# Attention exponentials: one ScalarE instruction per 512 columns instead of one per 1024

**Trace summary.** The page is one execution under the profiler, slowest core; times in us unless marked ns, Lnnn a source line. Parts: engine busy times, 40 slices in busy tenths (PEclk is TensorE's granted clock), DMA queues, the critical chain, the costliest instruction groups (busy, mean ns, idle before and its releaser), DMA issues.

```text
span 6743.4 us, 67878 instructions; the slowest of 8 cores (6682.4 to 6743.4 us)
## 1 busy us (share of the span) xinstructions
PE 5415.7 (80%) x24636; PEld 2302.7 (34%) x24976; DVE 1903.7 (28%) x3867; ACT 1452.6 (22%) x1942; POOL 8.8 (0%) x20
## 2 busy tenths in 40 slices
PE   3566666666666666999999998999989999989996
PEld 1222223122222212344444443444444444434343
DVE  2434150524325151122222222222222222222223
ACT  3131313132231313311211220221121121121120
POOL 0000000000000000000000000000000000000000
PEclk9656565565656555999999999999999998999898
DMA  2000000000000001334444444443444443444445
GB/s 80 7 1 7 1 7 4 4 7 1 7 1 7 1 4 38 111 124 144 134 141 147 131 142 133 143 148 128 142 146 131 147 125 120 142 135 139 127 134 175
DMA packets 162582, 583.52 MB, mean 87 GB/s; under 512 B 18754, under 2 KB 18882, under 8 KB 162258
## 3 DMA queue, kind: packets, MB, share of 16 engines
q1 hardware_dynamic: 159954, 570.76, 26.7%
q0 software_dynamic: 2304, 8.39, 0.3%
HBM read 570.69 MB, written 8.39 MB: 86 GB/s over the span
## 4 chain that ended last, share of the span: by engine, by line
PE 64%; DMA 12%; issue 9%; DVE 9%; ACT 6%; DVEq 0%; SPq 0%; ACTq 0%; another core or an unknown queue 0%; POOL 0%; POOLq 0%
PE pg L212 63%; DMA stg<-w 10%; ACT attnT L225 5%; DVE mqparts L452 3%; DVE w2bf L205 1%; DVE aot L536 1%; DVE mqbf L463 1%; DVE cols L460 1%; DMA y<-outsb 1%; DVE cols L533 1%; DVE w1bf L205 1%; PE pg L473 1%; DVEq L89 0%; PE pg L218 0%; DVE ysc L690 0%
## 5 line engine op out<-in xcount | busy, mean ns | idle before, releaser
L212 PE MATMUL pg<-xnT,w1bf 128*128 128x512 bf16 x8024 | 1849.8, 391 | 203.5 <-DVE w1bf L205 192.5
L212 PE MATMUL pg<-h_sb,w2bf 128*128 128x512 bf16 x8032 | 1811.2, 386 | 37.0 <-DVE ysc L690 27.9
L212 PEld LDWEIGHTS pg<-xnT,w1bf 128*128 128x128 bf16 x8192 | 818.2, 100 | 1234.3 <-issue 358.7
L212 PEld LDWEIGHTS pg<-h_sb,w2bf 128*128 128x128 bf16 x8192 | 810.5, 99 | 1035.2 <-issue 191.1
L225 ACT ACTIVATE h_sb<-pg,b1r_sb 128x512 bf16<-128x512 f32 x1024 | 703.6, 687 | 1343.4 <-PE pg L212 1300.3
L205 DVE CAST w1bf<-stg 128x1024 bf16<-128x1024 f32 x512 | 355.1, 694 | 1437.1 <-DMA stg<-w 1437.1
L212 PE MATMUL pg<-qh,kh 65*128 65x512 bf16 x1024 | 514.8, 611 | 272.4 <-ACT attnT L225 263.2
L452 DVE TENSOR_REDUCE mqparts<-pg 128x1 f32<-128x512 f32 x1024 | 623.7, 680 | 259.5 <-PE pg L212 259.5
L205 DVE CAST w2bf<-stg 128x1024 bf16<-128x1024 f32 x512 | 355.3, 694 | 986.6 <-DMA stg<-w 986.5
L225 ACT ACTIVATE attnT<-pg 128x1024 bf16<-128x1024 f32 x512 | 496.2, 1021 | 619.0 <-PE pg L212 619.0
L212 PE MATMUL pg<-kh,qh 64*128 64x512 bf16 x1024 | 488.7, 595 | 18.1 <-ACT kh L225 7.4
(11 more groups left out here) (66 smaller groups left out, 912.5 us busy)
## 6 DMA issues: line engine op xcount, KB each, us to landing
stg<-w SPq DMA_DIRECT2D x1024, 512.0 KB, 4.0
xring<-x SPq DMA_DIRECT2D x32, 512.0 KB, 4.4
stg<-wqk SPq DMA_DIRECT2D x32, 256.0 KB, 2.8
y<-outsb POOLq DMA_DIRECT2D x16, 512.0 KB, 5.3
stg<-wv SPq DMA_DIRECT2D x8, 512.0 KB, 4.7
stg<-proj SPq DMA_DIRECT2D x8, 512.0 KB, 3.8
b1r_sb<-b1r SPq DMA_DIRECT2D x1, 128.0 KB
ident_sb<-ident SPq DMA_DIRECT2D x1, 32.0 KB
```

The lines of the kernel that those rows point to most:

```text
L212: e.matmul(o, l, r, start=s, stop=t),
```

**Starting point.**

| what | value |
|---|---|
| time, median of 2 runs (lowest, highest) | 6851.38 us (6762.1, 6940.67) |
| the profiled execution's own time | 6744.95 us |
| its span, slowest core (fastest core) | 6743.4 us (6682.4 us) |
| TensorE busy | 5415.7 us, 80% |
| VectorE busy | 1903.7 us, 28% |
| ScalarE busy | 1452.6 us, 22% |
| exponentials into attnT, 512 instructions | 496.2 us busy, 1021 ns each |
| idle time of ScalarE ahead of them, until a matmul | 619.0 us |
| score matmuls of the second pass, 1024 instructions | 272.4 us idle ahead of them, 263.2 us of it until an exponential |

**Computes.**

```python
xn = _layernorm(x)
# attention, 16 heads of 64, 2048 positions
scores = jnp.einsum('bhqe,bhke->bhqk', q, k) * scale
attn = jax.nn.softmax(scores, axis=-1)
out = jnp.einsum('bhqk,bhke->bhqe', attn, v)
out = out @ proj_w.T + proj_b
# experts: top 2 of 8 gates weigh dense expert outputs
h = jax.nn.gelu(jnp.einsum('btd,edf->ebtf', xn, w1) + b1)
y = jnp.einsum('ebtf,efd->ebtd', h, w2) + b2
moe = jnp.einsum('ebtd,bte->btd', y, comb)
x = x + out + moe
```

**Change tried.** Before, an exponential follows every second key tile of a head and covers both halves of the page, 1024 columns; it waits for both matmuls and frees both halves. After, an exponential follows every key tile and covers 512 columns, one half; it waits for the one matmul and frees that half alone. There are 1024 exponentials instead of 512, over the same number of elements.

```diff
         for qc in range(NQC):
             exp_toks = [[], []]
-            tkp = [[], []]
             for kt in range(16):
                 for h01 in range(2):
                     b_ = 2 * ring + h01
...
                     aug_free[b_] = tk
-                    tkp[h01].append(tk)
-                    if kt % 2 == 1:
-                        ev = act(tkp[h01][-2:],
-                                 attnT[h01][:, (kt - 1) * QC:(kt + 1) * QC],
-                                 pg[page][:, :], AF.Exp,
-                                 scale=1.0 / 8.0)
-                        pread(page, 0, ev)
-                        pread(page, 1, ev)
-                        exp_toks[h01].append(ev)
+                    ev = act([tk],
+                             attnT[h01][:, kt * QC:(kt + 1) * QC],
+                             half(page, hh)[:, 0:QC], AF.Exp,
+                             scale=1.0 / 8.0)
+                    pread(page, hh, ev)
+                    exp_toks[h01].append(ev)
```

**Outcome.** Faster: a run takes 4.9% less time than it did.

The changed kernel takes 6434.29 us (median of 11 runs, lowest 6414.15) against 6786.9 us before (median of 10, lowest 6695.81). In some executions of either kernel the cores of one die show a lower granted clock and take longer (in one run of the changed kernel 0.79 and 6621.7 us, against 0.83 and 6422.2 us on the other die), so the ratio is taken over the undisturbed runs alone. It is 0.9513 with a 95% interval of 0.9464 to 0.9562: faster. From lowest run to lowest run the change is worth 281.7 us (6695.81 less 6414.15), 4.2%, a ratio of 0.958 that lies just above the interval, and that is the size to be explained.

A forecast was written before the change was run, and what follows sets the result against it. Alternating TensorE and ScalarE bound the second score pass, 256 rounds of 3.19 us; afterwards the busier engine sets 2.0 to 2.2 us. From 6762 us less about 285 came 6477 us, range 6380 to 6590.

The forecast's parts named there:

- The diagnosis of the idle gap: Second score pass: exponentials need and hold both page halves, so ScalarE idles 1.25 us of each 3.19 us round.
- The loop of one half: Second score pass: matmul and hand-over 0.68 us, exponential 0.60, return 0.14; 1.4 us, covered by four halves in rotation.
- ScalarE as the next limit: Second score pass after the change: the busier engine sets the round, 2.0 to 2.2 us; TensorE needs 1.72.
- its pitch: ScalarE's spacing of 512-column exponentials in the second score pass, estimated at 0.50 to 0.55 us.
- The fixed time of 0.2 us for each added instruction: Second score pass: 512 added instructions cost about 0.2 us of fixed time each, filling part of the gap.
- The gain: Second score pass: 1.0 to 1.19 us saved in each of 256 rounds, 255 to 305 us, about 285 taken.
- The base: Whole kernel before the change: 6762 us, the lowest run, from which the gain was subtracted.
- The way to no gain: Second score pass: 0.69 us exponentials plus exposed 0.14 us hand-overs, round 3.32 us, 33 us more, 6795 us; slower overall: 0.02.
- a gain from the clock: Later matmuls: denser TensorE work might raise its clock and gain a little more; counted as nothing.

**Why the prediction was right.**

The main cause is that the change ends the turns which TensorE and ScalarE took in the second score pass. Before, a 1024-column exponential tied the two halves of its PSUM page together, and ScalarE idled 1.25 us in every round of 3.19 us (a round is two key tiles for both heads, four score matmuls); after, the four halves rotate one by one, and 32 exponentials run without a gap in 15.79 us. The chunk, from the first exponential of 512 queries to the first of the next, falls from 37.90 to 28.98 us, 285 us over 32 chunks. The proof is in two kernels that part the width from the coupling: with 512-column exponentials that still waited for and freed both halves the chunk was 38.87 us and the kernel 6739.94 us, against 6692.47 for the kernel before on the same chip; with 1024-column exponentials and a second page for each head the chunk was 28.40 us and the kernel 6402.01 us.

- **The diagnosis of the idle gap was right.** The prediction put it down to an exponential that needs both halves and holds both until it ends. Undoing either half of that in the change costs time: with short exponentials that wait for their own matmul but free both halves only together the round was 2.40 us, with short ones that free their own half but wait for both matmuls 2.82, against 1.96 for the change and 3.32 with both coupled. Waiting for both matmuls is the dearer of the two.
- **The loop of one half was right.** It was taken as 0.68 us from a matmul's start to its exponential, 0.60 for that, and 0.14 back. Where both halves are freed only together, the same 0.68 and 0.14, with ScalarE's 0.98 + 0.60 for three queued exponentials, give the measured 2.40. Alone, the loop of 1.4 us is covered by four halves in rotation.
- **ScalarE as the next limit was right, its pitch a little too high.** The estimate was 0.50 to 0.55 us from one short exponential to the next and a round of 2.0 to 2.2; measured are 0.49 and 1.96. The fixed time of 0.2 us for each added instruction was too high for queued ones: two short exponentials take 0.98 us of ScalarE where one long one takes 0.92, 0.06 us more. In the kernel with the second page TensorE's weight loads came 0.43 us apart at the same granted clock where free halves were left, so 0.49 is not its own pace.
- **The gain was sized right, 285 us, but that it fits to the microsecond is luck.** The forecast charged 1.0 to 1.19 us to each of 256 rounds, 255 to 305 us, and took 285. Two misses cancel. The round fell from 3.19 to 1.96 us, by 1.23, more than the forecast had; but a chunk of eight rounds has only seven full intervals, which the sum overlooked, and ends of its own. So 8.49 us come from the exponentials of a chunk and 0.43 from the idle stretch around the matmuls against V, together 1.12 us a round.
- **The base was the term that was off.** The forecast subtracted 285 from 6762 us, the lower of two runs, and came to 6477; the median is 6434.29. Over ten runs the kernel before took 6695.81 at best, and that less 285 is 6411, against 6414.15 measured at best for the change. The page before held the hint: the spans of the cores of one run lay between 6682.4 and 6743.4 us, all for the same work.
- **The way to no gain did not occur.** It asked for 0.69 us for a short exponential and an exposed 0.14 us at each, a round of 3.32 us; where they were not queued the short ones took 0.60 us, and in the change no hand-over showed between them. The 3.32 us measured with both coupled is another sum: 2.07 us of exponentials and the old idle 1.25.
- **Not counting on a gain from the clock was right.** The granted clock of the score pass stays at 0.50, the lower level of 1.2 GHz. Behind it the clock even costs a little: the matmuls that form Q and K take 249.2 us and took 243.8, at a lower granted clock in most head pairs (0.87 after, 0.94 before in the fourth).

The Trainium skill, page "ScalarE: Activation LUTs", section "What ACT_TABLE_LOAD costs", gives 0.833 ns a column, 186 ns fixed with immediate scale and bias, and an overlap of some 93 ns between neighbours; an estimate from that page for the pitch of 512 columns is 186 + 427 - 93 = 520 ns. The trace agrees on the column (0.92 less 0.49 us over 512 columns is 0.84 ns), and puts the pitch lower, at 490 ns; the measurement decides.

The Trainium skill, page "PSUM — Partial Sum Buffer", section "PSUM bank collisions raise a hardware error", has semaphores guard PSUM by bank and quadrant of partitions, or more simply by bank. The same page's section "Specifications (TRN2)" gives a bank 512 float32 values in each partition, which is just one half of a page of this kernel. By that rule a half may be released alone, as the change does; no run here shows a collision.

**What to carry to other kernels.**

When two engines alternate on the same buffers and each is idle while the other works, look at what one consumer instruction waits for and frees; here it was that grain, and not the instruction's own cost, that set the round. There are two cures: a smaller grain, which costs a little more (two short exponentials take 0.98 us of ScalarE where one long one takes 0.92), or a second set of buffers at the old grain, which was the better by 0.58 us a chunk here, where the PSUM of another phase was idle in this one. Before a forecast gain is subtracted from a measured time, see how far the runs and the cores of the base lie apart.

**What was not expected of the hardware.**

In these traces a queued exponential's duration in the records is no measure of its cost. The duration of the exponentials (ns, min/median/max, in the view by tile) of the kernel after:

```profile
L225 ACT ACTIVATE attnT<-pg x1024: 591/766/966, 396.4 to 2355.6; 128x512 bf16<-128x512 f32 x171
```

and of the kernel with the same short exponentials coupled as before:

```profile
L225 ACT ACTIVATE attnT<-pg x1024: 592/601/619, 396.3 to 2671.1; 128x512 bf16<-128x512 f32 x171
```

The same instruction over the same columns lasts 601 ns where ScalarE starves and up to 966 where it never does, and the kernel with the longer records is the faster one by 326 us (6739.94 less 6414.15). The pitch, 0.49 us in both, is what to read.

TensorE's granted clock stayed at 0.50 through a score pass in which its records fill 15.12 of 16.00 us (before the change 15.60 of 26.00, at 0.50 too); a near-gapless row of score matmuls did not bring it up here.
